# Output projection with the two halves of its weights side by side, and attend's second half moved beside scores

**Trace summary.** The page is one execution under the profiler, slowest core; times in us unless marked ns, Lnnn a source line. Parts: engine busy times, 40 slices in busy tenths (PEclk is TensorE's granted clock), DMA queues, the critical chain, the costliest instruction groups (busy, mean ns, idle before and its releaser), DMA issues. The chain is left out here.

```text
span 1804.0 us, 41220 instructions
## 1 busy us (share of the span) xinstructions
PE 1697.2 (94%) x13040; PEld 1456.0 (81%) x13040; DVE 1287.5 (71%) x2854; ACT 1174.9 (65%) x2347; POOL 962.1 (53%) x1603
## 2 busy tenths in 40 slices
PE   5999999999999999999999999998547999999998
PEld 3788888888888888888888888887446898878897
DVE  8877777777777777777777777775685666656753
ACT  3877777777777777777777777777106444554453
POOL 7755455455454554554554554544205777656763
PEclk9999999999999999999999999999657999999999
DMA  4001010010010010010000100000302334323332
GB/s 137 19 15 32 25 35 24 23 35 23 23 35 23 23 35 23 23 35 23 29 30 23 35 23 23 31 19 28 114 0 63 73 79 95 84 61 72 71 72 24
DMA packets 56622, 75.00 MB, mean 42 GB/s; under 512 B 8160, under 2 KB 50400, under 8 KB 54496
## 3 DMA queue, kind: packets, MB, share of 16 engines
q1 hardware_dynamic: 44256, 56.92, 9.7%
q0 software_dynamic: 12288, 17.05, 5.9%
HBM read 48.51 MB, written 25.43 MB: 41 GB/s over the span
## 5 line engine op out<-in xcount | busy, mean ns | idle before, releaser
L768 PE MATMUL bank<-w_hi,h_hi 128*128 128x512 f32 x768 | 332.3, 433 | 4.4 <-POOL w_lo L297 2.2
L337 POOL TENSOR_TENSOR prob<-prob,p_inv 128x512 f32<-128x512 f32 x128 | 133.5, 1043 | 373.7 <-DVE p_inv L494 373.7
L768 PE MATMUL bank<-w_lo,h_hi 128*128 128x512 f32 x768 | 306.3, 399 | 0.0
L768 PE MATMUL bank<-w_hi,h_lo 128*128 128x512 f32 x768 | 305.2, 397 | 0.0
L348 POOL TENSOR_TENSOR raw<-raw,rstd 128x512 f32<-128x512 f32 x256 | 259.7, 1046 | 5.0
L647 ACT ACTIVATE sq<-raw 128x512 f32<-128x512 f32 x256 | 153.8, 624 | 97.5 <-DVE raw L458 97.4
L730 ACT ACTIVATE kbd<-bank,col_sb 64x512 f32<-64x512 f32 x256 | 198.7, 776 | 3.4
L666 ACT COPY pbd<-bank 64x256 f32<-64x256 f32 x512 | 187.6, 366 | 11.2
L458 DVE COPY raw<-bank 128x512 f32<-128x512 f32 x256 | 175.7, 687 | 8.9 <-PE bank L768 6.1
L466 DVE TENSOR_REDUCE ss<-sq 128x8 f32<-128x512 f32 x256 | 163.4, 679 | 25.0 <-ACT sq L647 24.6
L768 PEld LDWEIGHTS bank<-w_hi,h_hi 128*128 128x128 f32 x768 | 146.1, 190 | 35.2 <-issue 11.0
(11 more groups left out here) (145 smaller groups left out, 4347.6 us busy)
## 6 DMA issues: line engine op xcount, KB each, us to landing
tokx<-row SPq DMA_DIRECT2D x64, 132.0 KB, 1.8
xs<-in_x SPq DMA_DIRECT2D x64, 128.0 KB, 2.1
xr<-in_x SPq DMA_DIRECT2D x64, 128.0 KB, 2.1
out_x<-tok SPq DMA_DIRECT2D x64, 128.0 KB, 2.0
f_raw<-in_fc1T SPq DMA_DIRECT2D x8, 1024.0 KB
f_raw<-in_fc2T SPq DMA_DIRECT2D x8, 1024.0 KB, 4.8
raw<-in_wqkvT SPq DMA_DIRECT2D x4, 512.0 KB, 5.9
v_sb<-in_wqkvT SPq DMA_DIRECT2D x2, 512.0 KB, 8.0
```

The source lines that it names most:

```text
L337: nc.gpsimd.tensor_tensor(part, part, p_inv[:, half, :].unsqueeze(2).broadcast_to((P, HB, SEQ)), ALU.mult).then_inc(prob_done, 1)
L768: last = nc.tensor.matmul(qkv_bank[b % 3][:], hh[:, r, k, :], ww[:, k, cut], start=n == 0, stop=n == 3 * KD - 1)
```

**Old kernel.**

| what | value |
|---|---|
| median of 3 runs (lowest to highest) | 1805.61 us (1799.13 to 1806.01) |
| span of the profiled execution | 1804.0 us, the only time it has |
| TensorE busy, whole span | 1697.2 us, 94% |
| VectorE, ScalarE, GpSimd busy | 71%, 65%, 53% |
| stage A, steady stretch | about 60 to 1235 us |
| 24 projection matmuls of one tile, 256 columns each | starts from 612.66 to 615.50 us, 0.120 us apart but for the first (0.20 us) |
| qkv matmuls of 512 columns within a block | starts 0.234 us apart |
| L820 projection, mean of one | 296, 285 and 285 ns, 512 each |
| L448 residual added, 128x256 from PSUM | 0.42 us |

**Task.**

```python
h = _ln(x, ln1_g, ln1_b) + shift              # shift = silu(t) @ W_ada.T + b_ada
qkv = (h @ Wqkv.T).reshape(b, n, 3, H, HD)
q, k = _ln(qkv[:, :, 0]), _ln(qkv[:, :, 1])   # per head, with gains and biases
scores = einsum(q, k) / sqrt(HD)
o = einsum(softmax(scores), v)
x = x + o @ Wout.T                            # the output projection
gate = softmax(x @ Wgate.T)                   # then top-k tokens per expert, MLP, scatter-add
```

**Change tried.** The high and low parts of the projection's weights lie side by side in one tile `wo_both`. For each of the 8 chunks one matmul of 512 columns multiplies the high part of o with both (two results, in the two halves of the bank), and one of 256 columns adds the low part of o times the high weights to the left half. VectorE adds the two halves with two additions. The gate's logits move to the first columns of the bank. The second half of attend moves from between the last two qkv blocks to the next step, behind the second qkv block and ahead of scores; the transposes of xn move from between the first two qkv blocks to behind scores. VectorE and ScalarE follow that order. The last steps keep the old place of attend's second half.

```diff
-        logit = op_bank[:, D:D + E]
+        logit = op_bank[:, 0:E]
+        def tail(i):
+            return isinstance(i, int) and i >= NT + TAIL          # TAIL = 1
+        def second_halves(i, u):
+            before = [(i - 5, u - 5)] if not tail(i) or i == NT + TAIL else []
+            after = [(i - 4, u - 4)] if tail(i) else []
+            return before, after
 # VectorE, start of a step
-                    nc.vector.tensor_tensor(tok[:, r, :], op_bank[:, 0:D], xr[:, r, :], ALU.add).then_inc(tok_done, 1)
+                    nc.vector.tensor_tensor(tok[:, r, :], op_bank[:, D:2 * D], xr[:, r, :], ALU.add).then_inc(side_done, 1)
+                    dve.wait_ge(side_done, t + 1)
+                    nc.vector.tensor_tensor(tok[:, r, :], op_bank[:, 0:D], tok[:, r, :], ALU.add).then_inc(tok_done, 1)
 # VectorE, order of a step
                 copy_raw(0)
-                if not (isinstance(i, int) and i == 0):
-                    shifted(i, u)
                 copy_raw(1)
+                for t, v in before:
+                    low_o(t, v, 1)
                 subtract_max(0)
+                if not (isinstance(i, int) and i == 0):
+                    shifted(i, u)
                 reduce(0)
...
                 sum_probs(1)
-                low_o(1)
+                for t, v in after:
+                    low_o(t, v, 1)
 # ScalarE, order of a step
                 square(0)
                 square(1)
+                for t, v in before:
+                    high_o(t, v, 1)
...
                 keep_v(0)
-                high_o(1)
+                for at, v in after:
+                    high_o(at, v, 1)
                 keep_v(1)
 # TensorE, projection
-                    n = 0
                     for c in range(PAIRS):
-                        for oo, ww in ((o_hi, wo_hi), (o_hi, wo_lo), (o_lo, wo_hi)):
-                            last = nc.tensor.matmul(op_bank[:, 0:D], oo[:, r, c, :], ww[:, c, :],
-                                                    start=n == 0, stop=n == 3 * PAIRS - 1)
-                            n += 1
+                        both = wo_both[:, c, :, :].rearrange("p h d -> p (h d)")
+                        if c:
+                            nc.tensor.matmul(op_bank[:, 0:D], o_lo[:, r, c, :], wo_both[:, c, 0, :],
+                                             start=False, stop=False)
+                        last = nc.tensor.matmul(op_bank[:], o_hi[:, r, c, :], both,
+                                                start=c == 0, stop=c == PAIRS - 1)
+                        if not c:
+                            nc.tensor.matmul(op_bank[:, 0:D], o_lo[:, r, c, :], wo_both[:, c, 0, :],
+                                             start=False, stop=False)
 # TensorE, order of a step
                 qkv(i, u, 0)
+                qkv(i, u, 1)
+                for t, v in before:
+                    attend(t, v, 1)
+                scores(i, u, 0)
                 # transposes of xn
-                qkv(i, u, 1)
-                scores(i, u, 0)
...
                 qkv(i, u, 4)
-                if tail:
+                if tail(i):
                     project(i, u)
-                attend(i, u, 1)
+                for at, v in after:
+                    attend(at, v, 1)
                 qkv(i, u, 5)
                 # transposes of k
-                if not tail:
+                if not tail(i):
                     project(i, u)
```

More of the change, by code:

```diff
@@ L41 @@
 AHEAD = 4
+TAIL = 1
 LAST_SKEW = 7
@@ L115, in stage_a @@
         w_lo = a("w_lo", [P, KD, NW * BANK], F32R)
-        wo_hi = a("wo_hi", [P, PAIRS, D], F32R)
-        wo_lo = a("wo_lo", [P, PAIRS, D], F32R)
+        wo_both = a("wo_both", [P, PAIRS, 2, D], F32R)
         w_mean = a("w_mean", [P, KD * HB])
@@ L198, in stage_a @@
             sem(n) for n in ("tok_summed", "tok_meaned", "tok_squared", "row_done"))
-        op_full, tok_done, gt_full, tokT_done, gate_full, gmax_done, gexp_done, ginv_done, gate_done = (
-            sem(n) for n in ("op_full", "tok_done", "gt_full", "tokT_done", "gate_full", "gmax_done",
+        op_full, side_done, tok_done, gt_full, tokT_done, gate_full, gmax_done, gexp_done, ginv_done, gate_done = (
+            sem(n) for n in ("op_full", "side_done", "tok_done", "gt_full", "tokT_done", "gate_full", "gmax_done",
                              "gexp_done", "ginv_done", "gate_done"))
@@ L494, in sum_probs, with low_o @@
                         nc.vector.reciprocal(p_inv[:, half, :], p_sum[:, half, :]).then_inc(inv_done, 1)
-                def low_o(half):
-                    t, r = i - 4, (u - 4) % 2
+                def low_o(t, v, half):
+                    r = v % 2
                     if live(t):
@@ L503, in low_o @@
                                                 o_hi[:, r, part, :].bitcast(F32), ALU.subtract).then_inc(olo_done, 1)
+                before, after = second_halves(i, u)
                 copy_raw(0)
-                if not (isinstance(i, int) and i == 0):
-                    shifted(i, u)
-                else:
+                if isinstance(i, int) and i == 0:
                     centre(NQK - 1)
@@ L525, in step @@
                 reduce(3)
-                low_o(0)
+                low_o(i - 4, u - 4, 0)
                 guess(i, u)
@@ L570, in low_weights @@
                     nc.vector.tensor_tensor(
-                        wo_lo[:, cut, :], w_raw[n].rearrange("p (k c) -> p k c", c=D),
-                        wo_hi[:, cut, :].bitcast(F32), ALU.subtract).then_inc(wvo_lod, 1)
+                        wo_both[:, cut, 1, :], w_raw[n].rearrange("p (k c) -> p k c", c=D),
+                        wo_both[:, cut, 0, :].bitcast(F32), ALU.subtract).then_inc(wvo_lod, 1)
             ln_sums(0, 0)
@@ L621, in high_weights @@
                     cut = slice((n - NW) * PAIRS // NO, (n - NW + 1) * PAIRS // NO)
-                    nc.scalar.copy(wo_hi[:, cut, :], w_raw[n].rearrange("p (k c) -> p k c", c=D)).then_inc(w_hid, 1)
+                    nc.scalar.copy(wo_both[:, cut, 0, :], w_raw[n].rearrange("p (k c) -> p k c", c=D)).then_inc(w_hid, 1)
             ln_square(0, 0)
@@ L669, in place_probs, with high_o @@
                         last.then_inc(pbd_done, 1)
-                def high_o(half):
-                    t, r = i - 4, (u - 4) % 2
+                def high_o(t, v, half):
+                    r = v % 2
                     if live(t):
@@ L710, in step @@
                                          accum_out=g_sum[:]).then_inc(gexp_done, 1)
-                high_o(0)
+                high_o(i - 4, u - 4, 0)
                 t, r = i - 2, (u - 2) % 2
@@ L785, in scores, with attend @@
                 last.then_inc(s_full, 1)
-            def attend(i, u, half):
-                t = i - 4
+            def attend(t, v, half):
                 if not live(t):
@@ L797, in attend @@
                         last = nc.tensor.matmul(pv_bank[j * HD:(j + 1) * HD, c * P:(c + 1) * P],
-                                                v_sb[:, (u - 4) % 4, head * HD:(head + 1) * HD],
+                                                v_sb[:, v % 4, head * HD:(head + 1) * HD],
                                                 pbd[:, half * 4 + c, j, :], start=True, stop=True)
@@ L816, in project @@
                     need(pe, gexp_done, t)
-                    n = 0
                     for c in range(PAIRS):
-                        for oo, ww in ((o_hi, wo_hi), (o_hi, wo_lo), (o_lo, wo_hi)):
-                            last = nc.tensor.matmul(op_bank[:, 0:D], oo[:, r, c, :], ww[:, c, :],
-                                                    start=n == 0, stop=n == 3 * PAIRS - 1)
-                            n += 1
+                        both = wo_both[:, c, :, :].rearrange("p h d -> p (h d)")
[7 more added lines that the diff above has]
+                                             start=False, stop=False)
                     last.then_inc(op_full, 1)
             def step(i, u):
-                tail = isinstance(i, int) and i >= NT + 1
+                before, after = second_halves(i, u)
                 qkv(i, u, 0)
+                qkv(i, u, 1)
+                for t, v in before:
+                    attend(t, v, 1)
+                scores(i, u, 0)
                 t = i
@@ L861, in step @@
                 scores(i, u, 1)
-                attend(i, u, 0)
+                attend(i - 4, u - 4, 0)
                 t, r = i - 2, (u - 2) % 2
```

**Estimate beforehand.** The prediction took TensorE as the bound: 21 to 27 us saved there, less 1 to 2 us lost in the last steps, made about 22 us less, 1783 us, range 1771 to 1800 us.

**After the run.** The kernel now needs 2.2% more time.

The changed kernel takes 1840.99 us (median of 4 runs, 1838.21 to 1844.72), the kernel before 1802.37 us: a ratio of 1.0219, 95% interval 1.0195 to 1.0244. That is 38.6 us slower, where 22 us faster was forecast.

The account below looks back on a forecast made before the run.

Parts of the forecast that it names:

- The failed step: VectorE's middle part, with ScalarE's and GpSimd's, moves about 1 us later; about 1 us of slack ahead of each transpose.
- What TensorE saves: On TensorE, denser matmuls from projection and order together save 0.33 to 0.43 us per tile, times 64: 21 to 27 us.
- Attend's entry: On TensorE, attend starts 0.45 us after the last qkv matmul, 0.21 us too late; 0.1 to 0.2 us counted as saved.
- The new projection: Output projection on TensorE: 2.88 us before, 2.83 us after, saving 0.05 us per tile.
- The second addition fits: VectorE's second addition from PSUM, about 0.42 us, fits in the 1.87 us it idles before the first, waiting for the projection.
- The end: In the last steps the extra addition lies in the open chain: 1 to 2 us lost.
- The slower case: Later VectorE work delays probabilities past attend's first half; TensorE waits 0.8 us per tile, ending at 1831 us; slower: chance 0.08.

**Why the prediction was wrong.**

The forecast was 1783 us, from 21 to 27 us saved on TensorE and 1 to 2 us lost at the end. The main cause of the 1841 us is one wait that it did not price: in each step TensorE waits for a PSUM bank, 0.956 us in the mean, ahead of the transposes of the probabilities. 60 such steps are 57 us. With VectorE reading that bank earlier in its order, and nothing else changed, the wait was gone and the kernel took 1786.51 us, 0.9908 of the kernel before.

- **The failed step: VectorE's middle part "moves about 1 us later", against "about 1 us of slack ahead of each transpose".** The prediction shows no row for this slack, and speaks of no bank. The data of the transposes, the probabilities from GpSimd, were ready 2.18 us ahead of their turn (2.66 us before); what was not is the place that they are written to. The two transpose banks go round among eight users, and the user before the probabilities is xn. The change moved both xn's transposes and their reading by VectorE (it makes the shifted h from them) back, the reading by more: from right behind the first copy out of qkv's banks to behind the low part of o and the scores' maximum. Counted from the step's first qkv matmul, the scores' maximum starts 1.4 us later than before, much as forecast, but the reading ends 4.55 us later and the probabilities' turn comes only 0.88 us later. So the reading, which ended 2.77 us ahead of that turn, now ends 0.90 us behind it (means of 44 to 46 steps). With one qkv block (1.4 us) left between xn's transposes and the probabilities', VectorE made the low part of o, the maximum and the subtraction first, which took about 2 us up to the reading's start.
- **What TensorE saves: right.** Forecast were 0.33 to 0.43 us per tile, 0.05 us of it for the projection. With the wait removed a step takes 18.758 us against 19.153 us: 0.395 us less, of which the projection alone gives 0.058 us, so 0.34 us is the order. The first 512-column matmul after an fp32 block comes to its successor 0.317 us on, against 0.234 us; among the qkv blocks the number of such starts fell from five to three per step. Attend's entry, read as 0.21 us too late from one step, was the latest of 47; their mean is 0.147 us, and the forecast of 0.1 to 0.2 us for the entries covers what was saved, 0.14 us (0.147 + 0.088 us for attend and scores before, 0.093 us for attend after).
- **The new projection: right.** 0.05 us per tile was forecast, 0.058 us measured; alone it took 1799.09 us against 1800.49 us, 0.9991 (0.9971 to 1.0010).
- **The second addition fits: right, but not where it was thought to.** The forecast put it into VectorE's idle time ahead of the first addition, which hardly changed: 1.87 us in a step before, 1.79 us after. In the new order it goes into VectorE's wait for qkv's second block, which is 0.475 us in the mean with one addition and all but gone with two. With one addition and the new order the kernel took 1842.34 us, so the second addition has no share in the loss.
- **The end: a little too small.** 1 to 2 us were forecast for the extra addition; the last five distances between tiles grew by 2.5 us, and the first tile came 1.4 us later. With the new projection alone they grew by 0.9 us, with the new order alone by 1.0 us, so the order has a part in it that was not forecast.
- **The slower case was named with the wrong wait.** 1831 us was given for attend's first half waiting 0.8 us for late probabilities. In the change as made, attend's first half starts 0.925 us behind scores, as before; the wait is at the transposes, for the bank. That 1831 us is near the measured time is luck.

The account per step: 0.956 us waited less 0.395 us saved is 0.56 us, and 0.583 us was measured.

**What to carry to other kernels.**

When work moves later in a rotating set of buffers, check two things for its successor: when its data is ready, and when the buffer that it writes has been read. The reader has its own queue on its own engine, and its place there decides. Here it was moved together with the producer, and that was not enough: it also had to stand ahead of longer work in that queue. Not every earlier place is as good: with producer and reader both put back in their old places and the rest of the new order kept, a step took 19.058 us against 18.758 us. A saving of many small entry costs (here 0.4 us per step) is lost to one wait of 1 us that appears in each step, so list the waits that a new order could make before adding up what it saves.

**What the runs showed of the hardware.**

A short VectorE cast from SBUF to SBUF (128x256, fp32 to fp32r) took 0.29 to 0.30 us in all 46 steps of the changed kernel's stretch from 200 to 1100 us. With xn's transposes and their reading put back in their old place, so that the cast ran beside GpSimd operations of 1.05 us each, it took 0.51 to 1.10 us in 36 of 47 steps, and in all 36 it ended 0.19 to 0.20 us after GpSimd changed from one operation to the next. In the other 11 it took 0.29 to 0.30 us. The Trainium skill, "SBUF — State Buffer", section "SBUF: two separate sides", has a rule for it: GpSimd and a VectorE operation in a mode that uses two ports share one pair of ports, which whoever starts first keeps for its whole instruction, while the other is blocked. The trace agrees with that in these 36 steps: the cast's end follows the boundary of the GpSimd operation, not its own length. In which mode the cast ran, no run here shows.

Entering the 64-column tiles of scores or attend from a qkv block costs TensorE 0.09 us beyond the usual distance of 0.234 us, for attend in the change (0.093 us, 46 steps) as for scores before (0.088 us, 47 steps). Attend's second half before paid more, 0.147 us in the mean (0.123 to 0.212 us, 47 steps), and what the rest of that is was not found. Transposes, which are fp32 too but on 128 columns, pay nothing there (-0.005 to -0.001 us in the mean before), and scores behind attend starts 0.92 us on, as attend behind scores does. The Trainium skill, "TensorEngine Tiling (Array Packing)", section "Key Properties", says that a change of the tiling mode drains the engine. The 0.09 us fit it; no run here sets the tile's width apart from the rest.
